# Selective scan on eight cores: who keeps the scan's states, who weighs the input, and where B lies

## The diff under test

VectorE's copy of the states goes. The ring `h` becomes one tile `states` with one column more in each row: a scan writes columns 1 to 512 and GpSimd's product with C is written one column to the left, so that column 512 of the buffer keeps the last state. SyncE copies these columns for four pairs at a time by a DMA of 128 x 8 elements of four bytes, and whoever reuses a buffer waits for this copy. The ring has 8 buffers instead of 7. Backward directions now read the image in reverse, so that all scans run forward.

The product u = delta * x of a chunk moves from GpSimd (one instruction) to VectorE (one for each half); VectorE writes delta into PSUM and ScalarE copies it to SBUF. The test for small values is replaced by a minimum against the logarithm plus 2^-21, one VectorE instruction less for each half. B for VectorE's direct products (now n = 10, 12, 14) is spread over the partitions by a matmul into the PSUM bank `ps_p`; B for GpSimd's direct products (now n = 0, 2, 4, 6, 8) is still loaded into SBUF, into one buffer instead of two. Rows and B are prepared two chunks ahead instead of three.

```diff
-POOL_N = (2, 4, 6, 10, 14)
+POOL_N = (0, 2, 4, 6, 8)
-HR = 7
+HR = 8
+SAVED = 4
...
-        h = [p.sb(f"h{s}", [P, 2, CH]) for s in range(HR)]
+        states = p.sb("h", [P, HR, 2, 1 + CH])
+        h = [states[:, s, :, 1:1 + CH] for s in range(HR)]
+        hc = [states[:, s, :, 0:CH] for s in range(HR)]
...
+        def saved(x):
+            t, n = divmod(x, PAIRS)
+            return state_saved[n // SAVED], 16 * (t + 1)
...  (direct product)
             if x >= HR:
                 eng.wait_ge(y_summed, 2 * (x - HR) + 2)
+                eng.wait_ge(*saved(x - HR))
-            eng.wait_ge(b_loaded[hf], 16 * (t + 1))
-            return eng.tensor_tensor(h[x % HR][:, :, :], u_rep[:, q], halves(b_rep[:, hf, :], 2), ALU.mult)
+            if n in POOL_N:
+                eng.wait_ge(b_loaded, 16 * (2 * t + hf + 1))
+                weight = b_rep[:, :]
+            else:
+                eng.wait_ge(b_spread, t + 1)
+                weight = ps_p[:, :]
+            return eng.tensor_tensor(h[x % HR], u_rep[:, q], halves(weight, 2), ALU.mult)
...  (TensorE)
+                def spread_b(t):
+                    last = 2 * min(t + 2, T)
+                    pe.wait_ge(u_ready, last)
+                    pe.wait_ge(delta_ready, last)
+                    pe.wait_ge(spread_ready, 1)
+                    pe.matmul(ps_p[:, :], spread,
+                              rows[t % ROW_BUFS][0:2 * NS, :], start=True, stop=True).then_inc(b_spread, 1)
...
-                    if n == 8 and t + 2 < T:
+                    if n == 8:
+                        spread_b(t)
+                    if n == 14 and t + 2 < T:
                         expand_dt(t + 2, 0)
...  (ScalarE)
+                def copy_delta(t, half):
+                    act.wait_ge(u_ready, 2 * t + half + 1)
+                    act.activation(delta[:, half, :], ps_p[:, :], ACT.Copy).then_inc(delta_ready, 1)
...
-                    if n == 0 and 0 < t < T - 2:
-                        copy_b(t + 2)
+                    if n == 0 and t + 1 < T:
+                        log_dt(t + 1, 0)
                     if n == 1 and t + 1 < T:
-                        log_dt(t + 1, 0)
                         square_dt(t + 1, 0)
+                    if n == 3 and t + 1 < T:
+                        copy_delta(t + 1, 0)
...
+                    if n == 8 and t + 1 < T:
+                        copy_delta(t + 1, 1)
...  (VectorE)
+                def weigh(t, half):
+                    dve.wait_ge(sum_ready, 2 * t + half + 1)
+                    lines = [some.rearrange("p (a b) -> p a b", b=WW) for some in (u[:, half, :], ps_p[:, :])]
+                    dve.tensor_tensor(lines[0], lines[1], piece(xc, t, half), ALU.mult).then_inc(u_ready, 1)
+                def prepare(n, t, f):
                     if n in (2, 6) and t + 1 < T:
-                        small_or_log(t + 1, (2, 6).index(n))
-                        join_delta(t + 1, (2, 6).index(n))
+                        (near_zero, log_or_near)[f](t + 1, (2, 6).index(n))
+                    if n in (3, 7) and t + 1 < T:
+                        (add_relu, weigh)[f](t + 1, (3, 7).index(n))
...
-                        if f == 0 and x:
-                            save(x - 1)
+                        prepare(n, t, f)
...  (GpSimd)
-                        pool.wait_ge(state_saved, x + 1)
-                        pool.tensor_tensor(h[x % HR][:, :, :], h[x % HR][:, :, :], halves(c_rep[:, g, :], 2),
+                        pool.wait_ge(scanned, 2 * x + 2)
+                        pool.tensor_tensor(hc[x % HR], h[x % HR], halves(c_rep[:, g, :], 2),
                                            ALU.mult).then_inc(hc_ready, 1)
-                        prepare(n, t)
...  (SyncE)
+                def save(t, part):
+                    n = part * SAVED
+                    x = t * PAIRS + n
+                    sp.wait_ge(scanned, 2 * (x + SAVED))
+                    sp.dma_start(state[:, n:n + SAVED, :], states[:, x % HR:x % HR + SAVED, :, CH],
+                                 allow_slow_non_contiguous=True).then_inc(state_saved[part], 16)
...
                 for t in range(T):
                     store_rows(t)
+                    save(t - 1, 0)
                     sp.wait_ge(rows_stored, 16 * (t + 1))
                     load_b(t, 0)
                     for g in range(KINDS):
                         load_c(t, g)
+                    save(t - 1, 1)
                     for q in range(QUADS):
+                        if q == 2:
+                            save(t - 1, 2)
...
-                    load_b(t, 1)
+                    save(t - 1, 3)
                     for g in range(KINDS, NG):
                         load_c(t, g)
+                    load_b(t, 1)
```

More of the change, by code:

```diff
@@ L47 @@
 NEXT = 8
-HR = 7
+HR = 8
+SAVED = 4
+ROW_BUFS = 2
 RING = 4
@@ L52 @@
 LEAD = 1
+LOG_SLACK = 2.0 ** -21
 LN_SET = "natural_log_exp_and_others"
@@ L554, in selective_scan @@
         sq_bias = p.sb("sq_bias", [P, 1])
-        rows = [xd[:, s, :] for s in range(2)]
-        b_tok = [p.sb(f"b_tok{s}", [P, TILES, NS]) for s in range(3)]
+        rows = [xd[:, s, :] for s in range(ROW_BUFS)]
+        b_tok = [p.sb(f"b_tok{s}", [P, TILES, NS]) for s in range(2)]
         poly = p.sb("poly", [P, 2, CH])
-        relu = p.sb("relu", [P, 2, CH])
+        relu = p.sb("relu", [P, CH])
         delta = p.sb("delta", [P, 2, CH])
@@ L565, in selective_scan @@
         c_rep = p.sb("c_rep", [P, NG, CH])
-        b_rep = p.sb("b_rep", [P, 2, CH])
-        h = [p.sb(f"h{s}", [P, 2, CH]) for s in range(HR)]
-        state = p.sb("state", [P, 2, PAIRS])
+        b_rep = p.sb("b_rep", [P, CH])
+        states = p.sb("h", [P, HR, 2, 1 + CH])
+        h = [states[:, s, :, 1:1 + CH] for s in range(HR)]
+        hc = [states[:, s, :, 0:CH] for s in range(HR)]
+        state = p.sb("state", [P, PAIRS, 2])
         ps_p = p.ps("ps_p", [P, CH])
@@ L585, in selective_scan @@
         c_loaded = [p.sem(f"c_loaded{g}") for g in range(NG)]
-        b_loaded = [p.sem(f"b_loaded{g}") for g in range(2)]
+        b_loaded = p.sem("b_loaded")
         T = KD * CB
@@ L592, in piece @@
             k, c = divmod(t, CB)
-            c = c if k < 2 else CB - 1 - c
-            part = slice(c * ROWS, (c + 1) * ROWS)
+            part, along = slice(c * ROWS, (c + 1) * ROWS), slice(None)
+            if k >= 2:
+                first = N // WW - 1 - c * ROWS
+                part, along = slice(first, first - ROWS if first >= ROWS else None, -1), slice(None, None, -1)
             if half is not None:
-                return some[:, half, part, :] if k % 2 == 0 else some[:, half, :, part].rearrange("p h w -> p w h")
-            return some[:, :, part, :] if k % 2 == 0 else some[:, :, :, part].rearrange("p f h w -> p f w h")
+                return some[:, half, part, along] if k % 2 == 0 else some[:, half, along, part].rearrange("p h w -> p w h")
+            return some[:, :, part, along] if k % 2 == 0 else some[:, :, along, part].rearrange("p f h w -> p f w h")
         def grid(ap):
@@ L649, in project @@
                 def project(t):
[L651 to L654, removed]
+                    if t:
+                        pe.wait_ge(u_tok_ready, 2 * t)
                     for half in range(2):
@@ L663, in turn_b @@
                     for i in range(TILES):
-                        mm = pe.transpose(ps_u[:, i * 2 * NS:(i + 1) * 2 * NS], rows[t % 2][0:2 * NS, i * P:(i + 1) * P],
+                        mm = pe.transpose(ps_u[:, i * 2 * NS:(i + 1) * 2 * NS], rows[t % ROW_BUFS][0:2 * NS, i * P:(i + 1) * P],
                                           identity[0:2 * NS, 0:2 * NS])
@@ L672, in expand_dt @@
                         pe.wait_ge(delta_ready, 2 * t + half)
-                    pe.matmul(ps_p[:, :], dtw[:, t // CB, half * P:(half + 1) * P], rows[t % 2][2 * NS:XD, :],
+                        pe.wait_ge(u_ready, 2 * t + half)
+                    if t >= 2 and half == 0:
+                        pe.wait_ge(dbx_ready, dve_before(t - 1, 0))
+                    pe.matmul(ps_p[:, :], dtw[:, t // CB, half * P:(half + 1) * P], rows[t % ROW_BUFS][2 * NS:XD, :],
                               start=True, stop=True).then_inc(dt_ready, 1)
+                def spread_b(t):
[5 more added lines that the diff above has]
+                              rows[t % ROW_BUFS][0:2 * NS, :], start=True, stop=True).then_inc(b_spread, 1)
                 def turn_u(t, part):
-                    pe.wait_ge(u_ready, t + 1)
+                    pe.wait_ge(u_ready, 2 * t + 2)
                     if part:
@@ L695, in prepare @@
                         turn_u(t + 1, (9, 11).index(n))
[L696 to L699, removed]
+                    if n == 12 and t + 2 < T:
+                        project(t + 2)
+                    if n == 14 and t + 2 < T:
+                        turn_b(t + 2)
                 def turn(t, n):
@@ L749, in _ @@
                     turn_u(0, part)
-                for t in range(1, 3):
```

(102 more changed lines are left out.)

44 lines of the change are left out of this document (23 added, 21 removed).

## The computation

```python
delta = softplus(dts + dt_bias)              # [k, d, l], l = 4096
def step(h, inp):
    d_t, x_t, B_t, C_t = inp
    dA = exp(d_t[..., None] * As)            # As: [k, d, n]
    h = dA * h + (d_t * x_t)[..., None] * B_t[:, :, None, :]
    y = einsum('bkdn,bkn->bkd', h, C_t)
    return (h, y)
```

## The kernel as it stood

| | |
|---|---|
| time, median of 3 runs | 3699.75 us (3688.81 to 3762.11) |
| span of the profiled execution (core 6, the slowest) | 3741.4 us |
| spans of all cores | 3664.7 to 3741.4 us |
| VectorE busy over the span | 2982.6 us (80%) |
| GpSimd busy over the span | 1717.6 us (46%) |
| in the scan, 600 to 1000 us: PE, VectorE, ScalarE, GpSimd busy | 269.24, 342.97, 270.42, 327.74 of 400 us |
| the same stretch: granted TensorE clock, DMA share | 0.78, 0.38 |
| the same stretch: GpSimd's product with C idle until a VectorE state copy | 72.3 us in 75 waits |

### One profiled run, no edit

One profiled execution on the slowest core, in us unless ns is written; L12 is line 12 of the kernel. 1 busy time (PEld: TensorE's weight loads), 2 busy tenths in 40 slices (PEclk: granted clock), 3 DMA queues, 4 the chain that ended last, 5 costly groups with the idle time before them and its releaser, 6 DMA issues. The chain is left out here.

```text
span 3741.4 us, 40096 instructions; the slowest of 8 cores (3664.7 to 3741.4 us)
## 1 busy us (share of the span) xinstructions
PE 2768.9 (74%) x12271; PEld 1505.6 (40%) x12271; DVE 2982.6 (80%) x3581; ACT 2414.7 (65%) x3781; POOL 1717.6 (46%) x745
## 2 busy tenths in 40 slices
PE   5667676766666666667666667879999999987776
PEld 2222222222222222222222222538989899873323
DVE  7768989888888888888888866667888787857884
ACT  2266666666666666666666643537777777737994
POOL 3168888888888888888888860000000000000001
PEclk8777878777877777777777777788898898977998
DMA  4053434342525352534343410005576656640000
GB/s 161 32 117 75 114 73 115 70 114 70 117 71 114 75 114 75 113 75 110 79 104 85 100 45 9 1 25 91 90 106 89 98 95 99 95 57 6 1 1 6
DMA packets 160726, 288.46 MB, mean 77 GB/s; under 512 B 23128, under 2 KB 98264, under 8 KB 158688
## 3 DMA queue, kind: packets, MB, share of 16 engines
q1 hardware_dynamic: 160512, 285.90, 36.8%
HBM read 140.58 MB, written 11.01 MB: 41 GB/s over the span
## 5 line engine op out<-in xcount | busy, mean ns | idle before, releaser
L1046 POOL TENSOR_TENSOR h<-h,c_rep 128x1024 f32<-128x1024 f32 x512 | 1207.1, 2358 | 366.6 <-DVE state L976 366.6
L2555 POOL TENSOR_TENSOR gpart<-glate 128x256 f32<-128x256 f32 x8 | 5.8, 724 | 1503.0 <-ACT glate L2510 1502.4
L1008 DVE TENSOR_TENSOR_SCAN h<-ps_da,state,h 128x512 f32<-128x512 f32 x448 | 567.9, 1268 | 138.2 <-issue 103.9
L713 PE MATMUL ps_inflow<-common_sb,ub_tok 128*128 128x128 f32 x2048 | 407.2, 342 | 334.9 <-DVE h L1008 328.8
L1008 DVE TENSOR_TENSOR_SCAN h<-da_sb,state,ps_inflow 128x512 f32<-128x512 f32 x448 | 563.3, 1266 | 80.6 <-ACT ps_da L919 71.7
L730 PE MATMUL ps_y<-h,common_sb 128*32 128x512 f32 x2048 | 588.5, 752 | 47.7 <-POOL h L1046 47.7
L713 PEld LDWEIGHTS ps_inflow<-common_sb,ub_tok 128*128 128x128 f32 x2048 | 279.4, 172 | 675.0 <-DVE h L1008 382.0
L919 ACT ACTIVATE da_sb<-d_rep,neg_a 128x512 f32<-128x512 f32 x512 | 355.4, 716 | 300.2 <-DVE h L1008 298.0
L875 ACT ACTIVATE ub_tok<-u_rows,b_tok 128x256 f32<-128x256 f32 x1024 | 451.5, 495 | 3.6
L1994 ACT ACTIVATE v_hi<-s_ps_v 128x512 fp32r<-128x512 f32 x512 | 305.8, 599 | 186.2 <-PE s_ps_v L1930 177.6
L919 ACT ACTIVATE ps_da<-d_rep,neg_a 128x512 f32<-128x512 f32 x512 | 340.9, 684 | 107.6 <-DVE h L1008 105.4
(11 more groups left out here) (355 smaller groups left out, 4718.6 us busy)
## 6 DMA issues: line engine op xcount, KB each, us to landing
d_rep<-delta SPq DMA_DIRECT2D x512, 128.0 KB, 3.8
xt<-poly SPq DMA_DIRECT2D x512, 128.0 KB, 3.6
phi_in<-phi_table SPq DMA_DIRECT2D x256, 256.0 KB, 5.0
c_rep<-staged_bc SPq DMA_DIRECT2D x128, 256.0 KB
b_rep<-staged_bc SPq DMA_DIRECT2D x64, 256.0 KB
xt<-in_x_cm_dram SPq DMA_DIRECT2D x8, 512.0 KB, 8.2
m_plus<-in_m_plus_dram SPq DMA_DIRECT2D x4, 1024.0 KB, 6.0
m_minus<-in_m_minus_dram SPq DMA_DIRECT2D x4, 1024.0 KB, 9.2
```

The lines of the kernel that those rows point to most:

```text
L713: mm = pe.transpose(ps_r[f][:, i * P:(i + 1) * P], ub[hf][:, i, f * QUADS + q, :], identity)
L1008: dve.tensor_tensor_scan(h[x % HR][:, f, order], da[v % RING][:, order], inflow, start, ALU.mult, ALU.add).then_inc(scanned, 1)
L1046: pool.tensor_tensor(h[x % HR][:, :, :], h[x % HR][:, :, :], halves(c_rep[:, g, :], 2), ALU.mult).then_inc(hc_ready, 1)
```

## Forecast, written ahead of the run

The prediction took VectorE to bound the scan stage: 3,700 us less 223 for state copies, less 64 for faster products, plus 64 of new waiting gives 3,477, taken as 3,475 us; range 3,380 to 3,600 us.

## Timing with the edit

Change in run time: -2.6%.

The changed kernel takes 3598.7 us (median of 4 runs, 3592.02 to 3673.75), the kernel before 3694.89 us (median of 4). The ratio is 0.974, 95% interval 0.9712 to 0.9768: 2.6% faster, where 6.1% was forecast. The profiled execution of the changed kernel took 3592.02 us, its slowest core 3590.2 us.

What follows compares the result with a forecast made beforehand.

Steps and rivals of the forecast that it cites:

- VectorE's 512 state copies removed from its path, 223 us: Scan stage: 512 state copies of 436 ns each leave VectorE, on its path, saving 223 us.
- VectorE bounded the scan: Scan stage: VectorE sets the time, busy 343 of 400 us; GpSimd follows with 328 and waits for VectorE's state copies.
- GpSimd is no limit: Scan stage: GpSimd keeps 1,584 us of products, a floor that the stage of 2,028 us doesn't reach.
- Faster products, 64 us: VectorE's 96 direct products in the scan: B in PSUM takes each from 2,015 to about 1,350 ns, saving 64 us.
- Weighing for the dropped comparison at the same cost: VectorE in the scan: the comparison dropped and the weighing taken over cost about the same.
- Given back, 2 us of new waiting in each chunk: Around pair 3 and chunk start: VectorE waits through ScalarE's delta copies, 2 us in each of 32 chunks, 64 us lost.
- The strongest way to the other side: DMA: 4,096 four-byte elements per chunk delay replicated rows 10 us per chunk, 320 us, ending near 3,790 us; slower: chance 0.07.
- Range and chances: Whole kernel: 3,380 to 3,600 us in 8 cases of 10; faster by over 2% 0.86, within 2% 0.07, slower 0.07.

## Looking back

### Why the prediction had the direction right and the size wrong

**Main cause.** The gain is VectorE's 216 us of state copies taken off its path, and the shortfall is that their replacement, a DMA per four pairs, became a new wait. The changed kernel took 0.974 of the time before; with these DMAs and their waits left out it took 0.946 (3,489 us), within 14 us of the 3,475 us forecast. So the state DMAs cost about 102 us, 93 of them in the scan. With the same copies issued by ScalarE instead of SyncE the kernel took 0.956 (3,524 us), so about 67 of the 102 us come from SyncE issuing them, in the order of its loads and replications. The copy that stood behind two loads landed 14.1 us after the scans that it waited for, and 3.9 us after them when ScalarE issued it; how much of the 67 us is this order, and how much SyncE's time to issue, is not shown.

**VectorE's 512 state copies removed from its path, 223 us: right.** The kernel before, without its state copies and with nothing else changed, ran at 0.943 of its time, 209 us less. VectorE bounded the scan, as the prediction had it. In part the agreement of 223 and 209 is luck: VectorE's busy time fell by 138 us and its idle time by 71, and GpSimd, then busy 96% of the scan, would have stopped any further gain. In the changed kernel GpSimd is no limit (busy 1,467 of 1,912 us), as the prediction said too.

**Faster products, 64 us: right, 77 us in the trace.** With B in PSUM, VectorE's 96 products went from 2,015 to 1,214 ns each (estimate 1,350).

**Weighing for the dropped comparison at the same cost: nearly.** The multiply by x takes 844 ns on average, 1,004 in the stretches from 600 to 1,000 us, and the comparison took 659; 62 of them make 11 us. In all, VectorE's busy time in the scan fell by 256 us where 287 were summed. Groups don't sum to the stretch exactly, since neighbouring instructions overlap (448 scans of 1,269 ns count as 553.4 us busy).

**Given back, 2 us of new waiting in each chunk: the step that failed.** VectorE's idle time in the scan rose from 268 to 429 us, 5.0 us in each of 32 chunks, not 2. The sum counted ScalarE's copy of delta (behind which TensorE's transposes for pair 5 wait too) and nothing for the state copies. Without the state DMAs the idle time is 334 us, 66 us over that of before, close to the 64 us that the sum had. That the 66 us are ScalarE's delta copy alone is not shown; VectorE's four operations put together behind one scan, which releases ScalarE earlier, made the scan of the changed kernel 26 us shorter while the state copies were still there. The other 95 us are the missing term, 3.0 us a chunk. So everything but the states nets to about nothing, as the sum had it: 77 us of faster products against 66 us of new idle time.

**The strongest way to the other side: right in kind, wrong in place and size.** It feared that the many four-byte elements hold up the replicated rows by 10 us in each chunk. Landing of replicated rows did not get worse over the run (2.8 us against 3.8 us before, medians). What hurt was the other way round: the copy of states 4 to 7 stood behind the C loads (10.6 us to land in the median, where the copies of states 8 to 15 took 2.4), and the buffer of pair 4 could not be reused for pair 12, 4.7 us a chunk.

**Why one fix did not help.** Moving this one copy ahead of the loads removed its 146 us of waits and made the scan only 17 us shorter: ScalarE's logarithm, which the change had moved one pair earlier, then waited 125 us for the replication of delta instead of 6. With VectorE's operations put together as well, the logarithm waited 212 us, and GpSimd's product of pair 0 waited 130 us for the next state copy. Each pair's buffer and each chunk's delta hang on what SyncE issues one after the other, so in both runs a wait taken from one place appeared at another. The remaining 35 us, from 3,489 us without copies to 3,524 us with copies issued by ScalarE, are open: how much is the DMA's own latency and how much is ScalarE's time to issue was not separated.

**Range and chances.** The forecast of 3,475 us lies 124 us under the time, and the gain is less than half of the one forecast. That the range of 3,380 to 3,600 us holds 3,598.7 us, by 1.3 us, is luck: no step of the sum led there.

### What to carry to other kernels

When a small copy goes from a busy engine to a DMA, price it by what stands ahead of it at its place in the issuer's program and by who reuses the source buffer, not by its bytes: here a 4 KB copy took 2.4 us to land with little ahead of it and 10.9 us behind two loads, which also held back its issue by 3.5 us. To know a replacement's own price, run the kernel with the work left out on both sides: before without the copies (ratio 0.943) and after without them (0.946) agree within their intervals (the scans on core 0 took 1,797 and 1,818 us), so the rest of the change nets to about nothing and the shortfall is the copy's. Look at what bounds each of the two, too: here the first was at GpSimd's limit (busy 96% of the scan) and the second was not (81%), so that they agree does not mean that they would gain alike from a next change. Moving a single wait is a weak test where several users hang on one queue; take the whole user away first.

### What the runs showed of the hardware

VectorE's state copy of two columns took 0.13 to 2.35 us (median 0.25), and its direct product mostly about 1.2 or 2.5 us, depending on GpSimd. Core 0 before, VectorE and then GpSimd:

```profile
748.14 1.10 DVE L976 COPY state<-h 128x2 f32<-128x2 f32 x1
...
750.29 2.52 DVE L640 TENSOR_TENSOR h<-xt,b_rep 128x1024 f32<-128x1024 f32 x1
...
753.87 0.14 DVE L976 COPY state<-h 128x2 f32<-128x2 f32 x1
```
```profile
746.87 2.35 POOL L1046 TENSOR_TENSOR h<-h,c_rep 128x1024 f32<-128x1024 f32 x1
749.39 2.34 POOL L1046 TENSOR_TENSOR h<-h,c_rep 128x1024 f32<-128x1024 f32 x1 [0.17 <-DVE state L976]
```

The copy of 748.14 ended at 749.24, just as GpSimd's product did (749.22). VectorE's product of 750.29 ended 1.1 us after GpSimd's next one (751.73). The copy at 753.87, with GpSimd idle, took 0.14 us. This is the rule on core 0: 354 of the 512 copies ended within 0.06 us of a GpSimd instruction that had run beside them, and took 0.55 us on average; the other 158 took 0.14 us. So most of the copies' 216 us was waiting for GpSimd, not copying. The Trainium skill, "SBUF — State Buffer", section "SBUF: two separate sides", calls the ports that the two engines share an exclusive lock, held for a whole instruction, which a VectorE operation takes in a two-port mode, or with two SBUF inputs against a GpSimd operation that reads SBUF. The trace agrees: with one input in PSUM the same product took 1,214 ns on average. It also goes the other way: in the kernel before without its state copies, GpSimd's product with C, 2,367 ns in the median, took over 3,300 ns in 64 of 512 instances, and each of the 64 ran beside a VectorE product.

In the changed kernel GpSimd's own product with C became faster, 2,358 to 2,178 ns, though it works on as many elements. The missing state copies are not the reason, since its median without them alone was 2,367 ns; and GpSimd's product with B stayed at about 2,350 ns. What differs in the product with C is that it is now written one column to the left of where it is read; that this is the cause is not shown.
